# One state's share of the y sum moved from VectorE to ScalarE and GpSimd, and the first chunk's chain reordered

## The edit

State 4 of each chunk is treated apart (`OFF`): ScalarE writes `hT` times C to a new SBUF buffer `term` (two of them), and GpSimd adds it to `y`; VectorE skips these four sums of a chunk. Waits on `s_sum` become waits on `s_sum`, `s_term` or `s_added`. In the first chunk, the first transposes wait for `ident` alone and no longer for all early weights; TensorE makes extra transposes into `hT` (`stir`: 36 at the start, 16 after the input products, 4 after each dt product); the copy of `xs` goes from ScalarE to GpSimd, out of the chain to dt; a one-element softplus follows the copy of `brows`; and the second chunk's normalising comes 6 slots later (`early`). The fixed slots of many side pieces move by 1 to 6 slots, of which the cut diff shows the lists alone.

```diff
...
 gz = sb("gz", [P, J, T])
+term = [sb(f"term{i}", [P, DI]) for i in range(2)]
 m1w = [sb(f"m1w{i}", [P, K, P]) for i in range(NM1)]
...
-S_INP, S_DT, S_SOFT, S_SKIP = (5, 9, 17, 23), (36, 38, 39, 41), 44, (43, 47, 48, 50)
-S_GT, S_GELU = (22, 24), 25
+S_INP, S_DT, S_SOFT, S_SKIP = (5, 9, 16, 23), (36, 38, 39, 41), 44, (43, 46, 48, 50)
+S_GT, S_GELU = (21, 24), 25
 S_OWN = tuple(S_GELU + LA + 1 + i for i in range(1))
-S_YT, S_OUT, S_F1, S_F2 = (6, 8, 16, 18), (12, 13, 20, 22), (36, 39, 40, 42), (44, 46, 49, 51)
-S_M1, S_GATE, S_M2 = (6, 8, 11, 13, 14, 16, 18, 19), (26, 35, 35, 38, 42, 42, 45, 49), (52, 52, 56, 58, 60, 62, 65, 67)
+S_YT, S_OUT, S_F1, S_F2 = (6, 8, 14, 17), (11, 12, 20, 22), (36, 39, 40, 42), (44, 46, 49, 51)
+S_M1, S_GATE, S_M2 = (5, 8, 10, 12, 13, 15, 17, 18), (27, 33, 31, 38, 40, 41, 44, 49), (52, 53, 56, 58, 60, 62, 64, 66)
 assert S_M1[-1] < S_GT[0] < S_GT[1] <= S_GELU
+OFF = (4,)
+NON = DS - len(OFF)
+def aside(q):
+    return q % DS in OFF
+def sums(i):
+    q, j = divmod(i, J)
+    c, n = divmod(q, DS)
+    return J * (NON * c + n - sum(o < n for o in OFF)) + (0 if aside(q) else j)
+def terms(i):
+    q, j = divmod(i, J)
+    c, n = divmod(q, DS)
+    return J * (len(OFF) * c + sum(o < n for o in OFF)) + (j if aside(q) else 0)
+def wait_read(w, i):
+    if i >= 0:
+        if aside(i // J):
+            w.wait_ge(s_term, terms(i) + 1)
+        else:
+            w.wait_ge(s_sum, sums(i) + 1)
+def wait_added(w, i):
+    if aside(i // J):
+        w.wait_ge(s_added, terms(i) + 1)
+    else:
+        w.wait_ge(s_sum, sums(i) + 1)
...
-    return 30 if c == 1 else 0
+    return 24 if c == 1 else 0
...
     load_x(0)
-    for dst, src in ((ident[:, :], ident_in), (win_s[:, :, :], win), (wconv_s[:, :, :], wconv),
+    eng.dma_start(ident[:, :], ident_in).then_inc(s_ident, 16)
+    for dst, src in ((win_s[:, :, :], win), (wconv_s[:, :, :], wconv),
                      (bconv_s[:, :], bconv), (d_s[:, :], dvec), (alog_s[:, :, :], alog),
...
         w.wait_ge(s_scan, G * (q + 1))
-        w.wait_ge(s_sum, i - NHT + 1)
+        wait_read(w, i - NHT)
         for g in range(G):
...
+    def stir(n):
+        w.wait_ge(s_ident, 16)
+        for _ in range(n):
+            pe.transpose(hT[1][:, 0:P], ident[:, :], ident[:, :])
     def main(slot):
...
         for k in range(K):
-            yield at + 1 + 2 * k
+            yield at + 0 + 2 * k
+            if c == 0 and k == 0:
+                stir(36)
             w.wait_ge(s_xn, c + 1)
             if c == 0:
-                w.wait_ge(s_wfirst, N_WFIRST)
+                w.wait_ge(s_ident, 16)
             elif k:
...
                 w.wait_ge(s_glog, c + 1 if c else 0)
+            if c == 0:
+                w.wait_ge(s_wfirst, N_WFIRST)
             for k in range(K):
...
             t.then_inc(s_inp, 1)
+        if c == 0:
+            stir(16)
         for g in range(G):
...
                       start=True, stop=True).then_inc(s_dtmm, 1)
+            if c == 0:
+                stir(4)
         for j in range(J):
...
         else:
-            w.wait_ge(s_sum, i - J + 1)
+            wait_added(w, i - J)
         dve.scalar_tensor_tensor(
...
             scan(slot)
-        if 0 <= slot - G - 1 < J * NQ:
+        if 0 <= slot - G - 1 < J * NQ and not aside((slot - G - 1) // J):
             add_up(slot - G - 1)
...
         w.wait_ge(s_wfirst, N_WFIRST)
+        w.wait_ge(s_ident, 16)
         w.wait_ge(s_neg, 1)
...
         if c >= 2:
-            w.wait_ge(s_sum, J * DS * (c - 1))
+            w.wait_ge(s_sum, J * NON * (c - 1))
+            w.wait_ge(s_term, J * len(OFF) * (c - 1))
         dve.tensor_copy(cT[p][:, :, :], pre_ps[:, 0:J * XW].rearrange("p (j e) -> p j e", j=J)[:, :, DTR + DS:]
...
+    def make_term(i):
+        q, j = divmod(i, J)
+        c, n = divmod(q, DS)
+        w.wait_ge(s_hT, i + 1)
+        w.wait_ge(s_cT, c + 1)
+        w.wait_ge(s_added, terms(i) - len(term) + 1)
+        act.activation(term[terms(i) % len(term)][:, :], hT[i % NHT][:, :], ACT.Copy,
+                       scale=cT[c % 2][:, j, n:n + 1]).then_inc(s_term, 1)
     def main(slot):
+        if 0 <= slot - G - 1 < J * NQ and aside((slot - G - 1) // J):
+            make_term(slot - G - 1)
         if 0 <= slot + LA < TOTAL and (slot + LA) % STEPS not in S_OWN:
...
                 act.activation(xs[p][:, g, :], xs[p][:, g, :], ACT.Silu).then_inc(s_xs, 1)
-            w.wait_ge(s_xs, G)
-            act.activation(xs[1][:, :, :], xs[0][:, :, :], ACT.Copy).then_inc(s_xsk, 1)
         else:
...
             act.activation(xs[p][:, :, :], xs[p][:, :, :], ACT.Silu).then_inc(s_xs, 1)
-        yield at + 35
+        yield at + 34
         w.wait_ge(s_xpmm, c + 1)
...
         act.activation(brows[:, :], pre_ps[0:XW, :], ACT.Copy).then_inc(s_brows, 1)
+        if c == 0:
+            act.activation(scrap[:, :], mhalf[:, 0:1], ACT.Softplus)
         def raw(g):
...
+    def add_term(i):
+        q, j = divmod(i, J)
+        c, n = divmod(q, DS)
+        w.wait_ge(s_term, terms(i) + 1)
+        wait_added(w, i - J)
+        pool.tensor_tensor(y[c % 2][:, j, :], y[c % 2][:, j, :], term[terms(i) % len(term)][:, :],
+                           ALU.add).then_inc(s_added, 1)
     def main(slot):
+        if 0 <= slot - G - 1 < J * NQ and aside((slot - G - 1) // J):
+            add_term(slot - G - 1)
         if slot % 2:
...
         if c == 0:
+            yield at + S_INP[0] + G + 4
+            w.wait_ge(s_xs, G)
+            pool.tensor_copy(xs[1][:, :, :], xs[0][:, :, :]).then_inc(s_xsk, 1)
             return
         for g in range(G):
-            yield at + 50 + g
+            yield at + 51 + g
             w.wait_ge(s_dt, 2 * c + g // 2 + 1)
...
```

More of the change, by code:

```diff
@@ L130, in build_block @@
         post_ve, post_rs, post_mr = (sb(n, [P, J]) for n in ("post_ve", "post_rs", "post_mr"))
+        scrap = sb("scrap", [P, 1])
         carry = sb("carry", [P, DS, G])
@@ L145, in build_block @@
         pre_ps, side_ps, moe_ps = (ps(n, [P, T]) for n in ("pre_ps", "side_ps", "moe_ps"))
-        s_wfirst, s_wrest, s_out = sem("wfirst"), sem("wrest"), sem("out")
+        s_ident, s_wfirst, s_wrest, s_out = (sem(n) for n in ("ident", "wfirst", "wrest", "out"))
         s_x, s_xres = [sem(f"x{i}") for i in range(3)], [sem(f"xres{i}") for i in range(2)]
@@ L152, in build_block @@
         s_grow = [sem(f"grow{i}") for i in range(2)]
-        N_WFIRST, N_WREST = 10 * 16, 10 * 16
+        N_WFIRST, N_WREST = 9 * 16, 10 * 16
         s_ms, s_neg, s_css, s_csn, s_csp, s_nega, s_dskip, s_wrc = (
@@ L157, in build_block @@
         N_MS = 3
-        s_bu, s_dA, s_scan, s_carry, s_hT, s_sum = (
-            sem(n) for n in ("bu", "dA", "scan", "carry", "hT", "sum"))
+        s_bu, s_dA, s_scan, s_carry, s_hT, s_sum, s_term, s_added = (
+            sem(n) for n in ("bu", "dA", "scan", "carry", "hT", "sum", "term", "added"))
         (s_prest, s_prers, s_xn, s_tr, s_xnT, s_rtmm, s_glog, s_pad, s_inp, s_xpad, s_tap, s_conv,
@@ L286, in pre @@
                 if c > 2:
-                    yield STEPS * (c - 2) + 47
+                    yield STEPS * (c - 2) + 49
                     w.wait_ge(s_hres, 4 * (c - 2) - 2)
                     load_x(c)
-                yield STEPS * (c - 1) + 38
+                yield STEPS * (c - 1) + 33
                 w.wait_ge(s_brows, c + 1)
@@ L295, in attn @@
             def attn(c):
-                yield STEPS * (c + 1) + 69
+                yield STEPS * (c + 1) + 66
                 w.wait_ge(s_resid, 2 * c + 2)
@@ L609, in pre @@
                 t.then_inc(s_prest, 1)
-                yield at - 7 - early(c)
+                yield at - 6 - early(c)
                 w.wait_ge(s_prest, 2 * c + 1)
@@ L677, in attn @@
                 for r in range(2):
-                    yield at + (14, 23)[r]
+                    yield at + (14, 24)[r]
                     w.wait_ge(s_omm, 2 * c + r + 1)
@@ L683, in attn @@
                                       xn[b][:, 2 * r:2 * r + 2, :], ALU.add).then_inc(s_hres, 1)
-                yield from stats(2 * c, (at + 26, at + 25, at + 27))
+                yield from stats(2 * c, (at + 25, at + 26, at + 27))
                 for r in range(2):
@@ L692, in attn @@
                                       fb2_s[:, :].unsqueeze(1).to_broadcast([P, 2, DM]), ALU.add).then_inc(s_hres, 1)
-                yield from stats(2 * c + 1, (at + 52, at + 52, at + 53))
+                yield from stats(2 * c + 1, (at + 52, at + 51, at + 54))
             def finish():
@@ L868, in attn @@
                                    bias=fb1_s[:, m:m + 1], alpha=0.01).then_inc(s_fT, 1)
-                yield from normalize(2 * c + 1, at + 57)
+                yield from normalize(2 * c + 1, at + 56)
             def gating(c):
@@ L953, in pre @@
                 pool.tensor_tensor(pre_mr[:, :], pre_mr[:, :], pre_rs[:, :], ALU.mult).then_inc(s_prers, 1)
-                yield at - 6 - early(c)
+                yield at - 11 - early(c)
```

(20 more changed lines are left out.)

## The program it belongs to

```python
x  = layernorm(x)                                   # per row of 256
# Mamba branch, DI = 512 channels, DS = 16 states
xs, z = split(x @ in_proj_w.T)
xs = silu(causal_conv4(xs) + conv_b)
dt_r, Bm, Cm = split(xs @ x_proj_w.T)               # 16, 16, 16 columns
dt = softplus(dt_r @ dt_proj_w.T + dt_proj_b)
h[t] = exp(dt[t] * A) * h[t-1] + dt[t] * Bm[t] * xs[t]   # per channel and state
y[t] = sum_n h[t, :, n] * Cm[t, n] + D * xs[t]
m = (y * silu(z)) @ out_proj_w.T
a = ln(m + x);  a = ln(ffn(a) + a)                  # ffn: 256 -> 512 -> 256, leaky relu
# Expert branch, 8 experts of 128, the two best per row
e = sum_k gates[k] * (gelu(x @ w1[k] + b1[k]) @ w2[k] + b2[k])
out = x + a + e                                     # x after the first layernorm
```

## The kernel as it stood

| | |
|---|---|
| time, median of 3 runs | 2304.18 us (2303.43 to 2305.4) |
| profiled execution: time, span | 2302.64 us, 2300.8 us |
| mean granted TensorE clock | 0.938 |
| PE busy | 1983.6 us (86%) |
| VectorE busy | 2158.5 us (94%) |
| ScalarE busy | 1478.8 us (64%) |
| GpSimd busy | 1751.8 us (76%) |
| GpSimd, one product of 128x512 | 1.27 us |
| last product with wx_s of the first chunk ends | 29.4 us |
| ScalarE, normalising the second chunk, 4 instructions from 31.04 us | 2.07 us |
| ScalarE, table load ahead of the first softplus, at 38.45 us | 1.28 us |
| first scan starts | 45.69 us |

### Profiler output for the unedited kernel

The page is one execution under the profiler, slowest core; times in us unless marked ns, Lnnn a source line. Parts: engine busy times, 40 slices in busy tenths (PEclk is TensorE's granted clock), DMA queues, the critical chain, the costliest instruction groups (busy, mean ns, idle before and its releaser), DMA issues. The chain is left out here.

```text
span 2300.8 us, 29007 instructions
## 1 busy us (share of the span) xinstructions
PE 1983.6 (86%) x9474; PEld 1332.6 (58%) x9474; DVE 2158.5 (94%) x2877; ACT 1478.8 (64%) x2135; POOL 1751.8 (76%) x1443
## 2 busy tenths in 40 slices
PE   6789897988989899897988989899797988989786
PEld 3456474655647466474665647466474655647564
DVE  4989999999999999999999999999999999999992
ACT  6556757657576666756667576666756657576641
POOL 3687786978779587786878878697786967878771
PEclk8879899999999899999998989999999998999898
DMA  4111211212122122211222122222212222122210
GB/s 142 60 56 42 84 53 59 69 61 84 55 70 69 55 70 60 86 52 57 65 65 83 56 70 69 60 68 63 83 51 63 62 63 81 56 70 60 61 55 9
DMA packets 103642, 149.49 MB, mean 65 GB/s; under 512 B 10914, under 2 KB 53427, under 8 KB 103364
## 3 DMA queue, kind: packets, MB, share of 16 engines
q1 hardware_dynamic: 103492, 147.64, 21.2%
HBM read 138.43 MB, written 9.18 MB: 64 GB/s over the span
## 5 line engine op out<-in xcount | busy, mean ns | idle before, releaser
L911 POOL TENSOR_TENSOR bu<-xs,bbc 128x1024 f32<-128x1024 f32 x512 | 1204.5, 2357 | 206.8 <-DVE hrows L565 168.5
L743 ACT ACTIVATE dA_ps<-dt,alog_s 128x512 f32<-128x512 f32 x1008 | 685.5, 688 | 614.6 <-DVE hrows L565 609.6
L337 PE MATMUL hT<-ident,hrows 128*128 128x128 f32 x4096 | 637.0, 287 | 196.8 <-DVE y L577 195.5
L337 PEld LDWEIGHTS hT<-ident,hrows 128*128 128x128 f32 x4096 | 497.4, 147 | 494.7 <-DVE y L577 226.5
L577 DVE SCALAR_TENSOR_TENSOR y<-hT,cT,y 128x512 f32<-128x512 f32 x1024 | 744.5, 727 | 34.9 <-PE hT L337 32.2
L565 DVE TENSOR_TENSOR_SCAN hrows<-dA_ps,carry,bu 128x512 f32<-128x512 f32 x504 | 641.4, 1273 | 3.8 <-ACT dA_ps L743 2.9
L565 DVE TENSOR_TENSOR_SCAN hrows<-dA_ps,bu 128x512 f32<-128x512 f32 x504 | 609.9, 1210 | 9.7 <-ACT dA_ps L743 8.2
L520 PE MATMUL moe_ps<-xnT,m1w 128*128 128x512 f32 x512 | 245.6, 602 | 29.2 <-ACT hid L884 29.2
L541 PE MATMUL moe_ps<-m2w,hid 128*128 128x256 f32 x1024 | 249.3, 389 | 0.0
L541 PEld LDWEIGHTS moe_ps<-m2w,hid 128*128 128x128 f32 x1024 | 187.7, 192 | 42.7 <-issue 21.3
L1044 POOL TENSOR_TENSOR hid<-hid,grow 128x512 f32<-128x512 f32 x128 | 176.2, 1387 | 3.3 <-ACT hid L897 3.0
(11 more groups left out here) (176 smaller groups left out, 2305.6 us busy)
## 6 DMA issues: line engine op xcount, KB each, us to landing
bbc<-b_rows SPq DMA_DIRECT2D x256, 256.0 KB, 3.3
grow<-g_rows SPq DMA_DIRECT2D x128, 256.0 KB, 3.5
m1w<-in_m SPq DMA_DIRECT2D x128, 128.0 KB, 2.0
xn<-in_x SPq DMA_DIRECT2D x16, 512.0 KB, 5.3
xres<-in_x SPq DMA_DIRECT2D x16, 512.0 KB, 4.9
out_y<-hres SPq DMA_DIRECT2D x15, 512.0 KB, 3.2
win_s<-in_win SPq DMA_DIRECT2D x1, 1024.0 KB
f_s<-in_f SPq DMA_DIRECT2D x2, 512.0 KB
```

Of the source, the lines that this page charges most:

```text
L337: t = pe.transpose(hT[i % NHT][:, g * P:(g + 1) * P], hrows[:, (q * G + g) % NH, j * P:(j + 1) * P], ident[:, :])
L743: act.activation(dA_tile(s), dt[c % 2][:, g, :], ACT.Exp, scale=nega[:, g, n:n + 1]).then_inc(s_dA, 1)
L911: pool.tensor_tensor(bu[i % NBU][:, :, :], xs[c % 2][:, 2 * half:2 * half + 2, :], bbc[q % NBB][:, :].unsqueeze(1).to_broadcast([P, 2, T]) ...
```

## On the chip

Change in run time: -2.5%.

The time fell from 2304.28 to 2247.22 us (median of 4 runs, 2242.46 to 2249.56): 57.1 us less, ratio 0.975, 95% interval 0.9739 to 0.9761. The forecast was 2256 us, range 2240 to 2276.

A forecast was written before the change was run, and what follows sets the result against it. VectorE, busy 853.14 of 880 us from 120 to 1000 us, was taken to set the pace between first chunk and tail. Sum: 2304.2 - 46.5 + 6 - 8 = about 2256 us, range 2240 to 2276 us.

The forecast's parts named there:

- VectorE as the only limit of the middle: Between first chunk and tail: VectorE sets the pace, busy 853.14 of 880 us from 120 to 1000 us.
- The new slots at zero: Side pieces in later chunks: the forecast sum has no term for moving them to other slots.
- 46.5 us of VectorE's time for the sums: Middle: 64 of 1024 sums leave VectorE at 727 ns each, saving 46.5 us.
- 6 us lost to late exponentials: Slots just ahead of each Gelu burst: fuller ScalarE delivers exponentials late, costing 0.4 us a chunk, 6 us in all.
- 8 us from the first chunk: First chunk: 3.5 us for order, 1.3 table, 4 TensorE kept turning, 1 back for bbc loads; 8 us saved.
- their net 40.5: Middle: 46.5 us saved by the moved sums less 6 us for late exponentials, given as about 40 us.
- The slower outcome that was priced: Ahead of Gelu: late exponentials and in-order waits add 3.9 us a chunk, 62 us, about 2312 us; chance of slower 0.03.

## Looking back

### Why the time and range were right, and which steps were not

**The main cause.** The kernel is faster because 64 sums of VectorE went to engines with room, and because the side pieces moved to other slots (of the 64 into which a chunk is cut), so that VectorE is not held up when it arrives sooner. Neither does it alone. With the sums put back alone the kernel took 2284.7 us, so they bring 37.5 us of the 57.1. Moved into the kernel before without any new slot, they brought 5.8 us (2297.0 us against 2302.8). The new slots and the new first chunk without the sums brought 18.1 us (2284.7 against 2302.8), and the first chunk has no measurable part in it. That the sums need the new slots is shown; of the single slots, only some were tried. With the sums moved and TensorE's pieces of slots 0 to 20 earlier the kernel took 2284.9 us, and what brings the other 37.7 us is shown in part: the wait for the C values of the next chunk (8.4 us, below). The larger rest is VectorE's waiting in slots 0 to 7, 1.79 us a chunk there and 0.03 in the kernel after, which was not traced to one piece.

**VectorE as the only limit of the middle: this step failed.** The prediction let VectorE set the pace from the first chunk to the tail, and took the whole 46.5 us of its moved work, less 6, off the time. But just ahead of and in the slots of the moved sums TensorE was as full. Windows of slots 16 to 19 and 20 to 23 of the eighth chunk of the kernel before (length, busy PE, PEld, DVE, ACT, POOL, granted clock, DMA share, GB/s):

```profile
1048.84:1056.83 7.99, 7.99 (x38) 4.76 (x36) 7.99 (x11) 6.31 (x11) 6.43 (x4) 1.00 0.20 66
1056.83:1066.20 9.37, 9.03 (x48) 6.71 (x47) 9.34 (x12) 4.25 (x7) 4.73 (x3) 1.00 0.17 57
```

With the sums moved alone VectorE's idle time rose from 3.7 to 6.2 us a chunk in the profiled execution (the slowest of ten, at 2304.9 us), all that it had been spared: its busy time fell by 38.5 us, 2.4 us a chunk. Two thirds of the rise are waits in slots 20 to 27, for a projection and transposes of TensorE, which has no gap in the slots of the moved sums, and for a convolution tap behind one of its products. One third is in slots 0 to 7, in just those stretches where TensorE's clock was at half for a part, so that its mean was 0.80 or 0.84: 14 of 26 stretches of four slots, 6 in the kernel before, none in the kernel after. Moving VectorE's reader of a projection one slot on gave no gain (2301.1 us), with the waiting now at the next transposes. Moving TensorE's own pieces of slots 0 to 20 one or two slots earlier as well, with the pieces that read them, took the time to 2284.9 us and VectorE's idle time in slots 20 to 27 from 1.84 to 0.29 us a chunk. The Trainium skill ("Trainium Kernel Development and Optimization", Performance Expectations) warns that matmul busy time is a bad metric of the distance to the peak, as matmuls are pipelined. The trace agrees as far as it goes: TensorE is shown 100% busy in slots 16 to 19 before, where VectorE kept its pace. What told the limit was that VectorE waited and TensorE had no gap.

**The new slots at zero: the term that was missing.** The sum priced the many moved pieces at nothing. With one of them put back (the second skip product in slot 47 for 46) the kernel took 2255.7 us, 8.4 us more, and a wait of 13.5 us in all of VectorE ahead of its copy to cT, the next chunk's C values, was back; it had stood in the trace of before. A second part can be read off the traces but was not tried alone: in slots 0 to 3 TensorE was idle for 1.22 us a chunk before and for 0.15 us after, and VectorE's idle time in slots 0 to 7 went from 0.63 to 0.03 us a chunk, with the sums moved or not. The places also depend on each other. With the new slots and the old first chunk, ScalarE's copy to dtrT (what the dt products read) in slot 35 for 34 cost 11.9 us (2259.1 against 2247.2 us), as GpSimd then waited for loads that SyncE issues behind it. In the kernel before it stood in slot 35 without that cost, where SyncE waited in slot 38 and not in slot 33.

**46.5 us of VectorE's time for the sums: too large by a tenth.** Between the kernel after with and without the sums on VectorE its busy time differs by 41.3 us (2153.2 and 2111.9), or 0.65 us a sum, not 0.727. VectorE's timeline in the kernel after shows why:

```profile
1029.15 1.28 DVE L616 TENSOR_TENSOR_SCAN hrows<-dA_ps,carry,bu 128x512 f32<-128x512 f32 x1
1030.35 0.73 DVE L628 SCALAR_TENSOR_TENSOR y<-hT,cT,y 128x512 f32<-128x512 f32 x1
1030.99 4.80 DVE L616 TENSOR_TENSOR_SCAN hrows<-dA_ps,carry,bu 128x512 f32<-128x512 f32 x4
```

The sum starts 0.08 us before the scan ends, and the next scan 0.09 us before the sum ends: 1030.35 to 1030.99 is 0.64 us. Over the 817 sums of this trace that touch both neighbours the mean distance is 0.644 us.

**6 us lost to late exponentials: right in kind, and it cost little.** In the new layout these waits are 13.3 us with the sums moved and 4.1 us with them put back, 9.2 us more. But the waits for transposes fall from 30.7 to 23.8 us, and VectorE's idle time in a chunk is the same within 0.05 us.

**8 us from the first chunk: nothing came that can be measured.** With the old chain put back the kernel took 2247.23 us, the same as with the new one (2247.22 us), with intervals of some 3 us to either side. The reordering and the early table load did act: the copy to dtrT starts at 27.1 us instead of 33.0, the table load at 28.2 instead of 38.5. But the four extra transposes behind each dt product lie on the chain: the four products started 1.7 us apart before, and 1.8 and then 3.0 us apart after, and TensorE's granted clock was 0.50 from 36 to 40 us in both kernels (two dt instructions 1.91 us before, 2.07 us after). So the first scan starts 2.7 us earlier, not 8, and at 38.7 us instead of 43.0 without these transposes (2242.9 us in all, not clear of the same intervals). Even the 2.7 us are given back in some executions. The second chunk's first scan starts at 185.4 us in the kernel before and at 185.9 us in the new one with the old chain. With the new chain it starts at 181.3 us in the profiled execution of the kernel after, but at 188.1 us with the second skip product in slot 47 and at 185.7 us with the sums put back, of which the four sums account for some 2.6 us.

**Why the range held.** The sums brought 3 us less than their net 40.5, the first chunk 8 us less, and the slots some 18 to 20 us that were not in the sum. That errors of both signs cancelled to 9 us was luck: with the sums alone, which by the same working gives 2264 us, the time was 2297.0. The slower outcome that was priced, ScalarE late ahead of Gelu, did not come, though ScalarE is busy 7.94 of 8 us there.

### What to carry to other kernels

Before work is taken off the engine that is busy 97% of the time, look in its own stretch for a second engine that is just as full, and move that one's pieces out of the stretch as well; otherwise the gain turns into waits for it. Price an instruction of a full queue by the distance between starts, not by its duration. Where a wait comes in some chunks only, compare the engines and the granted clock of a chunk with it and one without. In a kernel woven at fixed slots every moved slot is a change of its own, and its worth depends on the others: one was worth 8 us and another 12 us here, more than a whole reworked prologue. When an undo takes back more than one line, look in the trace where the time went before giving it to the line that was meant.

### What the runs showed of the hardware

Consecutive VectorE instructions overlap in the records by 0.08 to 0.09 us, so that four scans of 1.26 to 1.28 us take 4.80 us. The Trainium skill ("VectorE: DVE Perf Modes", section "The DRAIN you can't avoid") states that the next operation does not start until the pipe is empty, and that one that is not held starts earlier. The records of this trace show the start ahead of the end, as in the second case.

In slots 0 to 7 of the later chunks one and the same kernel had TensorE's granted clock at 1.00 in some chunks and at a mean of 0.80 or 0.84 over four slots in others. The kernel before, where TensorE was idle for 1.22 us in slots 0 to 3 of a chunk, had the low clock in 6 of 26 stretches of four slots, and the kernel after, with 0.15 us idle, in none. Each low stretch of the kernel before came with 1.1 us or more of waiting on VectorE. In one of them TensorE stood idle for 1.05 us, and then ran at half clock (1.2 GHz) from 601 to 604 us.

Small transposes did not keep TensorE's clock up in the first chunk. The first four instructions of the input products took 1.98 us with the 36 ahead of them and 3.78 us before (3.78 us again with the old first chunk put back), though the windows show a granted clock of 1.00 from 12 to 20 us in both kernels. At the dt products the clock fell to half all the same, as these windows show (length, busy PE, PEld, DVE, ACT, POOL with instructions, granted clock, DMA share, GB/s). The kernel before, then the kernel after:

```profile
36.00:40.00 4.00, 4.00 (x6) 1.55 (x5) 0.00 (x0) 2.74 (x4) 0.00 (x0) 0.50 0.65 184
```

```profile
36.00:40.00 4.00, 4.00 (x13) 2.31 (x12) 0.00 (x0) 1.68 (x3) 1.70 (x1) 0.50 1.01 345
48.00:52.00 4.00, 3.31 (x31) 3.08 (x29) 3.10 (x4) 3.58 (x7) 2.98 (x4) 1.00 0.20 71
```

The second line of the kernel after, in which TensorE transposes and does routing products after the first scan, is at 1.00. The kernel that differs from it in one later slot (the second skip product in 47) has half clock there, and VectorE waits 3.2 us for those products, as it did in the kernel before:

```profile
48.00:52.00 4.00, 3.31 (x17) 2.91 (x16) 2.65 (x3) 3.30 (x6) 2.45 (x3) 0.50 0.39 134
```

Why the clock comes back in one execution and not in another is left open, and so are the 7 us between the runs of the kernel after.
